# Early weight pieces and two write-back units per expert in a routed feed-forward stage

## The chip, the cores and the metric

The kernel runs on the 8 cores of one Trainium2 chip. Each core takes 2048 of the 16384 tokens with 128 neighbours on each side (2304 columns), and no core sends anything to another. The time is the device time of the slowest core, in microseconds (us). The median of three runs is 2587.81 us (2580.7 to 2590.47).

## The reference

One layer of three steps over x, of shape (2, 8192, 1024): half a routed feed-forward step, attention within a window of 128 tokens to each side, and half a feed-forward step again with the same weights.

```
x = L0_attn_x
x = x + 0.5 * ffn(layernorm(x), gate_w, expert_w)
x = x + attn(layernorm(x), Wqkv, Wout, bout)   # 16 heads of 64, rotary, window (128, 128)
x = x + 0.5 * ffn(layernorm(x), gate_w, expert_w)

def ffn(x, gate_w, expert_w):                  # 8 experts, H = 1024
    chosen = argmax(einsum('bsh,eh->bse', x, gate_w), -1)
    onehot = one_hot(chosen, 8)
    expert_out = einsum('bsh,efh->bsef', x, expert_w)
    return x + einsum('bsef,bse->bsf', expert_out, onehot)
```

The expert weights are an input like any other, and the kernel multiplies by all eight.

## The kernel before

x is kept in fast memory for the whole run as `x_sb`, features on the partitions in 8 blocks of 128, tokens along the free dimension. `emit_ffn` is called for the first and for the third step, `emit_attn` between them, with a barrier behind each.

**Before the experts.** `emit_ffn` computes mean and reciprocal deviation per token (`emit_stats`), the gate scores (`pg`), and from them a one-hot row per token, which goes to memory and comes back spread over the partitions as the masks `mkbuf`.

**The experts.** The 2304 tokens go in five chunks (index `ti`): four of 512 and one of 256. Within a chunk the loop runs over 8 experts e and, for each, 4 pieces h. A piece is a quarter of an expert's weights (two blocks of 128 features by 1024 outputs in bf16, 512 KB). Per piece: one DMA, issued by GpSimd (POOL), puts it in one of the four slots of `webuf`; one VectorE (DVE) multiplication makes `lmbuf`, the centred input `xc` times the mask; and 16 matmuls add to `pd`, which fills all 8 banks of PSUM with one chunk's result. A slot is loaded again when the matmuls of its piece are done, so a load is issued when PE finishes the piece that is four places ahead of it.

**First pass.** In the first chunk of the first step the pieces come as float32 from the input `wexpT` and are cast on the way; SyncE (SP) writes each back as bf16 to `wexp_bf` once it has landed (the semaphores w0 to w3 say so), and the slot is free only after that write too (tee0 to tee3). All later loads read `wexp_bf`.

**Between chunks.** When a chunk's last matmul is done, DVE and ScalarE (ACT) copy `pd` to `ev8` (phase 1), which frees PSUM. What is left (phase 2) is eight units, one for each block d of 128 features: `emit_phase2_d` runs four elementwise operations over the chunk's tokens in `uscr` and adds to `x_sb`. Units 0 to 3 run on DVE, 4 to 7 on POOL. They are put in the list `pending` and taken out of it during the next chunk, one at the top of each expert; those of the last chunk run at its end.

**Order.** Nothing is scheduled: each engine runs its instructions in the order in which the Python code emitted them, and semaphores join the engines. So what stands ahead of a load on POOL or ahead of an `lmbuf` on DVE delays it. The centred input of the next chunk, `xc`, is one large DVE operation at expert 6; the masks of the next chunk are issued by SP at expert 5. Every matmul, elementwise operation and DMA is issued by a helper, hence the lines L93, L104, L128 and L150 of the profile; the names of the tiles tell them apart (an f behind a name is the feed-forward stage, at the attention).

Of the kernel before, what the change touches and what calls it, by code (L numbers as in the profile page):

```python
# [9 lines left out]
BF16 = mybir.dt.bfloat16  # L10
# [147 lines left out]
def build_program(cfg: CFG, phases=("ffn0", "attn", "ffn1")):  # L158
# [8 lines left out]
    wexp_d = nc.dram_tensor("wexpT", [8, D, D], F32, kind="ExternalInput").ap()  # L167
# [6 lines left out]
    webf_d = nc.dram_tensor("wexp_bf", [8, 128, KC * D], BF16,  # L174
                            kind="Internal").ap()
# [5 lines left out]
    b = B(nc, stack)  # L181
# [110 lines left out]
    def emit_ffn(ffn_idx):  # L292
        tag = f"f{ffn_idx}"
        with ExitStack() as fs:
            sb = lambda n, sh, dt: fs.enter_context(
                nc.sbuf_tensor(n + tag, sh, dt))
            meanr = sb("meanr", [1, T], F32)
            rstdr = sb("rstdr", [1, T], F32)
            rmr = rowtmp[0:1, 0:T]
            emit_stats(tag, 0, T, meanr[:], rstdr[:], rmr)  # L300

            hrb_sb = sb("hrb", [128, T], F32)
# [98 lines left out]

            xc = sb("xc", [128, 2 * KC * 512], BF16)
            mkbuf = sb("mkbuf", [128, 2 * 8 * 512], BF16)
            webuf = sb("webuf", [128, 4 * 2048], BF16)
            lmbuf = sb("lmbuf", [128, 4 * 1024], BF16)
            ev8 = sb("ev8", [128, KC * 512], BF16)
            uscr = sb("uscr", [128, 2 * 512], F32)
            pd = fs.enter_context(nc.psum_tensor("pd" + tag, [128, 4096], F32))
            wsem = ["w0", "w1", "w2", "w3"]
            tsem = ["tee0", "tee1", "tee2", "tee3"]  # L410
            wload = [b.count[s] // 16 for s in wsem]
            wfree = [0, 0, 0, 0]
            wtee = [0, 0, 0, 0]
            lmfree = [0, 0, 0, 0]
            sidx = 0
            piece_tee = [0] * 32
            tcs = cfg.tchunks()

            x3 = x_sb[:].rearrange("p (k t) -> p k t", t=T)
# [50 lines left out]
            pending = []  # L470
            drain_w = {}
            ph2 = {"dve": 0, "pool": 0}
            for ti, (t0, w) in enumerate(tcs):
# [5 lines left out]
                for e in range(8):  # L479
                    if pending:  # L480
                        cc, eng = pending.pop(0)()
                        ph2[eng] = cc
                    if e == 5 and ti + 1 < len(tcs):
                        b.wait("sp", "dve", lm_last[(ti + 1) % 2])
                        mk_next = load_masks(ti + 1, tcs[ti + 1][0],
                                             tcs[ti + 1][1])
                    if e == 6 and ti + 1 < len(tcs):
                        xc_next = gen_xc(ti + 1, tcs[ti + 1][0], tcs[ti + 1][1])
                    for h in range(4):
                        buf = sidx % 4  # L490
                        if wfree[buf]:
                            b.wait("pool", "pe", wfree[buf])
                        if wtee[buf]:
                            b.wait("pool", tsem[buf], wtee[buf])
                        if ffn_idx == 0 and ti == 0:
                            dst = webuf[:, buf * 2048:
                                        (buf + 1) * 2048].rearrange(
                                "p (k f) -> p k f", f=1024)
                            src = wexp_d[e, h * 256:(h + 1) * 256, :].rearrange(
                                "(k p) f -> p k f", p=128)  # L500
                        else:
                            piece = e * 4 + h
                            if ffn_idx == 0:
                                b.wait("pool", tsem[piece % 4],
                                       piece_tee[piece])
                            else:
                                for ts_ in tsem:
                                    b.wait("pool", ts_, b.count[ts_])
                            dst = webuf[:, buf * 2048:(buf + 1) * 2048]
                            src = webf_d[e, :, h * 2048:(h + 1) * 2048]  # L510
                        wload[buf] += 1
                        b.dma("pool", wsem[buf], dst, src)
                        if ffn_idx == 0 and ti == 0:
                            b.wait("sp", wsem[buf], 16 * wload[buf])
                            wtee[buf] = b.dma(
                                "sp", tsem[buf],
                                webf_d[e, :, h * 2048:(h + 1) * 2048],
                                webuf[:, buf * 2048:(buf + 1) * 2048])
                            piece_tee[e * 4 + h] = wtee[buf]
                        b.wait("pe", wsem[buf], 16 * wload[buf])  # L520
                        sl2 = (e * 4 + h) % 4
                        if lmfree[sl2]:
                            b.wait("dve", "pe", lmfree[sl2])
                        b.wait("dve", "dve", xc_dve)
                        b.wait("dve", msem, mk_w)
                        lm3 = lmbuf[:, sl2 * 1024:(sl2 + 1) * 1024].rearrange(
                            "p (k f) -> p k f", f=512)
                        lmr = b.tt(
                            "dve", lm3[:, :, 0:w],
                            xc3(mp)[:, 2 * h:2 * h + 2, 0:w],  # L530
                            mkbuf[:, mp * 4096 + e * 512:
                                  mp * 4096 + e * 512 + w]
                            .unsqueeze(1).broadcast_to((128, 2, w)),
                            ALU.mult)
                        b.wait("pe", "dve", lmr)
                        pec = 0
                        for kk in range(2):
                            k = h * 2 + kk
                            first = (e == 0 and k == 0)
                            last = (e == 7 and k == 7)  # L540
                            for d in range(KC):
                                if first and d in drain_w:
                                    eng2, c2 = drain_w.pop(d)
                                    b.wait("pe", eng2, c2)
                                pec = b.mm(
                                    pd[:, d * 512: d * 512 + w],
                                    webuf[:, buf * 2048 + kk * 1024 + d * 128:
                                          buf * 2048 + kk * 1024 + (d + 1) * 128],
                                    lmbuf[:, sl2 * 1024 + kk * 512:
                                          sl2 * 1024 + kk * 512 + w],  # L550
                                    first, last)
                        lmfree[sl2] = pec
                        wfree[buf] = pec
                        sidx += 1
# [10 lines left out]
                pending = [  # L565
                    (lambda d=d, t0=t0, w=w, p1=p1, p1a=p1a:
                     emit_phase2_d(d, t0, w, p1, p1a))
                    for d in range(KC)]
# [573 lines left out]
```

How the kernel before makes its waits and increments, by code:

```python
    def emit(self, eng, fn, inc=None, n=1):  # L68
        if inc is None:
            self.ops[eng].append(fn)
            return 0
        self.count[inc] += n
        s = self.sems[inc]
        self.ops[eng].append(lambda E, fn=fn, s=s, n=n: fn(E).then_inc(s, n))
        return self.count[inc]
# [1 line left out]
    def wait(self, eng, sem, val=None):  # L77
        if val is None:
            val = self.count[sem]
        if val <= 0:
            return
        key = (eng, sem)
        if self.hw.get(key, 0) >= val:
            return
        self.hw[key] = val
        s = self.sems[sem]
        self.ops[eng].append(lambda E, s=s, v=val: E.wait_ge(s, v))
```

## Time and profile before

| | |
|---|---|
| median of three runs | 2587.81 us |
| the profiled execution, its own time | 2584.99 us |
| span of its slowest core (core 1) | 2583.4 us |
| spans of the eight cores | 2563.3 to 2583.4 us |
| mean granted TensorE clock | 0.794 to 0.799 |
| PE, DVE, ACT, POOL busy | 80%, 33%, 17%, 16% |
| matmuls of the experts (`pdf`) | 5120, 1048.7 us busy |

The span is from the first to the last instruction of core 1, and the traced execution took 1.6 us more than it. The experts' matmuls take five stretches in each feed-forward step, from 234 to 854 us and from 1986 to 2546 us; between lies the attention, and ahead of each stage the statistics and the gate. The granted clock is a share of 2.4 GHz; 0.5 is the lower level of 1.2 GHz.

### The profile page before, as it was taken

Reading aid. Unit: us, or ns where it says so; the run is one execution under the profiler, and the core shown is the slowest. Engines: PE = TensorE matmul, PEld = TensorE weight load, DVE = VectorE, ACT = ScalarE, POOL = GpSimd, SP = SyncE. Lnnn points to the kernel's source line nnn. Section 1 sums busy time; section 2 is a strip of 40 time slices with the busy share of each in tenths; the row PEclk is TensorE's granted clock in tenths of the full one; section 3 lists DMA queues with packets and bytes.
Section 4 is the critical chain, followed back from the end, with each engine's and each line's share of the span. In section 5 each row is a group of like instructions: output and inputs, shape, how many; then the busy total and the mean of one; then the engine's idle time right before and its main releaser. Section 6 shows DMA issues by size and latency. Waiting matters only on the chain.

```text
span 2583.4 us, 27883 instructions; the slowest of 8 cores (2563.3 to 2583.4 us)
## 1 busy us (share of the span) xinstructions
PE 2064.9 (80%) x9872; PEld 1036.9 (40%) x9872; DVE 856.8 (33%) x1704; ACT 448.3 (17%) x1059; POOL 401.3 (16%) x511
## 2 busy tenths in 40 slices
PE   1695768989897479968987896899595989898973
PEld 0582223434446234423433342434391434344452
DVE  1203113332323344245234424433303233333232
ACT  1300000000000105611650372155400000000000
POOL 0000111515245200000000000000000115151533
PEclk9656889999998786579567656956656999999997
DMA  7004997455456652001100200100002554444565
GB/s 185 1 1 96 183 193 181 139 147 150 132 159 196 123 130 87 1 33 66 39 33 33 72 1 33 66 1 2 32 1 58 153 148 147 139 147 139 155 188 203
DMA packets 78117, 257.60 MB, mean 100 GB/s; under 512 B 9232, under 2 KB 20496, under 8 KB 73888
## 3 DMA queue, kind: packets, MB, share of 16 engines
q0 software_dynamic: 57648, 203.28, 29.6%
q1 hardware_dynamic: 20336, 52.55, 6.7%
q8 instruction: 83, 1.36, 0.2%
q14 instruction: 50, 0.41, 0.1%
HBM read 249.27 MB, written 33.63 MB: 110 GB/s over the span
## 4 chain that ended last, share of the span: by engine, by line
PE 71%; DMA 11%; DVE 8%; issue 3%; POOL 2%; ACT 2%; SPq 1%; DVEq 0%; POOLq 0%; ACTq 0%
PE pdf L93 33%; PE pss L93 11%; PE pq L93 5%; PE pgf L93 5%; DMA webuff<-wexpT 4%; PE pspt L98 4%; PE pv L93 4%; DMA webuff<-wexp_bf 3%; PE pbf L93 3%; PE pso L93 2%; DMA wexp_bf<-webuff 2%; POOL uscrf L104 2%; SPq L150 1%; PE pba L93 1%; DVE xc_at L104 1%
## 5 line engine op out<-in xcount | busy, mean ns | idle before, releaser
L93 PE MATMUL pdf<-lmbuff,webuff 128*128 128x512 bf16 (+1 forms) x5120 | 1048.7, 368 | 156.3 <-DVE lmbuff L104 77.3
L93 PEld LDWEIGHTS pdf<-lmbuff,webuff 128*128 128x128 bf16 x5120 | 509.7, 100 | 695.1 <-issue 221.3
L104 DVE TENSOR_TENSOR lmbuff<-xcf,mkbuff 128x1024 bf16<-128x1024 bf16 (+1 forms) x320 | 216.8, 687 | 689.3 <-PE pdf L93 676.3
L150 POOL DMA_DIRECT2D webuff<-wexp_bf x288 | 154.6, 537 | 984.0 <-PE pdf L93 820.5
L125 ACT CAST ev8f<-pdf 128x1024 bf16<-128x1024 f32 (+1 forms) x20 | 17.6, 929 | 1433.5 <-PE pdf L93 1433.5
L111 DVE TENSOR_SCALAR pn_bf_at<-p_at,rc_at 128x384 bf16<-128x384 f32 x256 | 96.0, 417 | 239.7 <-PE pspt L98 238.1
L141 ACT ACTIVATE p_at<-pss,negc_at 128x384 f32<-128x384 f32 x256 | 148.0, 591 | 36.1 <-PE pss L93 35.5
L93 PE MATMUL pss<-biasq_sb,idb 128*128 128x384 bf16 x256 | 128.4, 501 | 15.4 <-DVE k_sb_at L104 15.4
L93 PE MATMUL pss<-k_sb_at,q_sb_at 64*128 64x384 bf16 x256 | 127.6, 498 | 0.0
L93 PE MATMUL pgf<-gwT_sb,x_sb 128*128 128x8 f32 x576 | 123.2, 361 | 0.0
L93 PEld LDWEIGHTS pgf<-gwT_sb,x_sb 128*128 128x128 f32 x576 | 123.0, 333 | 0.0
L125 ACT COPY pt_sb_at<-pspt 128x768 bf16<-128x768 bf16 x128 | 102.5, 801 | 98.0 <-PE pso L93 89.8
L93 PE MATMUL pq<-xc_at,wbufA_at 128*128 128x256 bf16 (+1 forms) x512 | 101.8, 354 | 18.8 <-DVE q_sb_at L104 18.8
L98 PE MATMUL pspt<-idb,pn_bf_at 128*128 128x128 bf16 x768 | 105.1, 310 | 2.7 <-ACT pt_sb_at L125 2.7
L125 ACT CAST qraw_at<-pq 128x512 bf16<-128x512 f32 x96 | 49.4, 515 | 331.9 <-PE pq L93 295.2
L93 PE MATMUL pv<-wbufA_at,xc_at 128*128 128x512 bf16 x384 | 92.2, 406 | 17.8 <-DVE x_sb L104 14.7
L93 PE MATMUL p1f<-xb_g,ones_bf 128*1 128x512 bf16 (+1 forms) x80 | 34.5, 435 | 72.6 <-ACT xq_g L141 57.1
L141 ACT ACTIVATE xq_g<-x_sb 128x512 bf16<-128x512 f32 (+1 forms) x144 | 71.5, 550 | 118.3 <-DVE outq_at L111 50.5
L98 PEld LDWEIGHTS pspt<-idb,pn_bf_at 128*128 128x128 bf16 x768 | 71.6, 138 | 42.5 <-issue 42.5
L150 POOL DMA_DIRECT2D webuff<-wexpT x32 | 22.5, 708 | 366.7 <-PE pdf L93 309.0
L93 PEld LDWEIGHTS pq<-xc_at,wbufA_at 128*128 128x128 bf16 x512 | 53.2, 105 | 61.0 <-issue 30.9
L128 DVE CAST xb_g<-x_sb 128x512 bf16<-128x512 f32 (+1 forms) x144 | 49.2, 375 | 71.4 <-DMA gwT_sb<-gwT 49.5
(120 smaller groups left out, 1577.3 us busy)
## 6 DMA issues: line engine op xcount, KB each, us to landing
webuff<-wexp_bf POOLq DMA_DIRECT2D x288, 512.0 KB, 4.8
webuff<-wexpT POOLq DMA_DIRECT2D x32, 512.0 KB, 12.6
wexp_bf<-webuff SPq DMA_DIRECT2D x32, 512.0 KB, 9.3
wbufA_at<-wqkv_bf POOLq DMA_DIRECT2D x6, 2048.0 KB, 8.4
wbufB_at<-wqkv_bf POOLq DMA_DIRECT2D x6, 2048.0 KB, 8.4
x_sb<-xT SPq DMA_DIRECT2D x8, 1152.0 KB
mkbuff<-onehot_sc SPq DMA_DIRECT2D x64, 128.0 KB, 5.0
outT<-x_sb SPq DMA_DIRECT2D x8, 1024.0 KB, 10.4
```

Source lines behind the costliest of these rows:

```text
L93: E.matmul(a, b, c, start=st, stop=sp, tile_position=tp),
L98: "pe", lambda E, a=ps, b=in_, c=ident: E.transpose(a, b, c),
L104: eng, lambda E, o=out, x=a0, y=a1, op=op: E.tensor_tensor(o, x, y, op),
L111: lambda E, o=out, x=a0, s=s1, op=op: E.tensor_scalar(o, x, s, None, op),
L125: "act", lambda E, o=out, i=in_: E.copy(o, i), inc="act")
L128: eng, lambda E, o=out, i=in_: E.tensor_copy(o, i), inc=inc)
L141: E.activation(o, i, f, bias=b, scale=s, accum_out=a),
L150: eng, lambda E, o=out, i=in_: E.dma_start(o, i), inc=sem, n=16)
```

## The change

Three things change, all in `emit_ffn`.

- The tile `webuf` and its counters are set up ahead of `emit_stats`, and a new function `issue_piece` holds the code that waits for a slot, issues the load and, in the first pass, issues SP's write to `wexp_bf`.
- The four pieces of expert 0 of the first chunk are issued by it ahead of `emit_stats`. In the loop it is called for all others.
- At the top of experts 0 to 3 a second unit is taken out of `pending`. So the eight units of a chunk run two by two during experts 0 to 3 of the next: d = 0 and 1, 2 and 3 on DVE, 4 and 5, 6 and 7 on POOL.

```diff
--- before.py
+++ after.py
@@ -297,6 +297,47 @@
             meanr = sb("meanr", [1, T], F32)
             rstdr = sb("rstdr", [1, T], F32)
             rmr = rowtmp[0:1, 0:T]
+
+            webuf = sb("webuf", [128, 4 * 2048], BF16)
+            wsem = ["w0", "w1", "w2", "w3"]
+            tsem = ["tee0", "tee1", "tee2", "tee3"]
+            wload = [b.count[s] // 16 for s in wsem]
+            wfree = [0, 0, 0, 0]
+            wtee = [0, 0, 0, 0]
+            piece_tee = [0] * 32
+
+            def issue_piece(e, h, buf, first_pass):
+                if wfree[buf]:
+                    b.wait("pool", "pe", wfree[buf])
+                if wtee[buf]:
+                    b.wait("pool", tsem[buf], wtee[buf])
+                wload[buf] += 1
+                if ffn_idx == 0 and first_pass:
+                    dst = webuf[:, buf * 2048:(buf + 1) * 2048].rearrange(
+                        "p (k f) -> p k f", f=1024)
+                    src = wexp_d[e, h * 256:(h + 1) * 256, :].rearrange(
+                        "(k p) f -> p k f", p=128)
+                    b.dma("pool", wsem[buf], dst, src)
+                    b.wait("sp", wsem[buf], 16 * wload[buf])
+                    wtee[buf] = b.dma(
+                        "sp", tsem[buf],
+                        webf_d[e, :, h * 2048:(h + 1) * 2048],
+                        webuf[:, buf * 2048:(buf + 1) * 2048])
+                    piece_tee[e * 4 + h] = wtee[buf]
+                else:
+                    piece = e * 4 + h
+                    if ffn_idx == 0:
+                        b.wait("pool", tsem[piece % 4], piece_tee[piece])
+                    else:
+                        for ts_ in tsem:
+                            b.wait("pool", ts_, b.count[ts_])
+                    b.dma("pool", wsem[buf],
+                          webuf[:, buf * 2048:(buf + 1) * 2048],
+                          webf_d[e, :, h * 2048:(h + 1) * 2048])
+
+            for h0 in range(4):
+                issue_piece(0, h0, h0, True)
+
             emit_stats(tag, 0, T, meanr[:], rstdr[:], rmr)
 
             hrb_sb = sb("hrb", [128, T], F32)
@@ -401,19 +442,12 @@
 
             xc = sb("xc", [128, 2 * KC * 512], BF16)
             mkbuf = sb("mkbuf", [128, 2 * 8 * 512], BF16)
-            webuf = sb("webuf", [128, 4 * 2048], BF16)
             lmbuf = sb("lmbuf", [128, 4 * 1024], BF16)
             ev8 = sb("ev8", [128, KC * 512], BF16)
             uscr = sb("uscr", [128, 2 * 512], F32)
             pd = fs.enter_context(nc.psum_tensor("pd" + tag, [128, 4096], F32))
-            wsem = ["w0", "w1", "w2", "w3"]
-            tsem = ["tee0", "tee1", "tee2", "tee3"]
-            wload = [b.count[s] // 16 for s in wsem]
-            wfree = [0, 0, 0, 0]
-            wtee = [0, 0, 0, 0]
             lmfree = [0, 0, 0, 0]
             sidx = 0
-            piece_tee = [0] * 32
             tcs = cfg.tchunks()
 
             x3 = x_sb[:].rearrange("p (k t) -> p k t", t=T)
@@ -480,6 +514,9 @@
                     if pending:
                         cc, eng = pending.pop(0)()
                         ph2[eng] = cc
+                    if e < 4 and pending:
+                        cc, eng = pending.pop(0)()
+                        ph2[eng] = cc
                     if e == 5 and ti + 1 < len(tcs):
                         b.wait("sp", "dve", lm_last[(ti + 1) % 2])
                         mk_next = load_masks(ti + 1, tcs[ti + 1][0],
@@ -488,35 +525,8 @@
                         xc_next = gen_xc(ti + 1, tcs[ti + 1][0], tcs[ti + 1][1])
                     for h in range(4):
                         buf = sidx % 4
-                        if wfree[buf]:
-                            b.wait("pool", "pe", wfree[buf])
-                        if wtee[buf]:
-                            b.wait("pool", tsem[buf], wtee[buf])
-                        if ffn_idx == 0 and ti == 0:
-                            dst = webuf[:, buf * 2048:
-                                        (buf + 1) * 2048].rearrange(
-                                "p (k f) -> p k f", f=1024)
-                            src = wexp_d[e, h * 256:(h + 1) * 256, :].rearrange(
-                                "(k p) f -> p k f", p=128)
-                        else:
-                            piece = e * 4 + h
-                            if ffn_idx == 0:
-                                b.wait("pool", tsem[piece % 4],
-                                       piece_tee[piece])
-                            else:
-                                for ts_ in tsem:
-                                    b.wait("pool", ts_, b.count[ts_])
-                            dst = webuf[:, buf * 2048:(buf + 1) * 2048]
-                            src = webf_d[e, :, h * 2048:(h + 1) * 2048]
-                        wload[buf] += 1
-                        b.dma("pool", wsem[buf], dst, src)
-                        if ffn_idx == 0 and ti == 0:
-                            b.wait("sp", wsem[buf], 16 * wload[buf])
-                            wtee[buf] = b.dma(
-                                "sp", tsem[buf],
-                                webf_d[e, :, h * 2048:(h + 1) * 2048],
-                                webuf[:, buf * 2048:(buf + 1) * 2048])
-                            piece_tee[e * 4 + h] = wtee[buf]
+                        if not (ti == 0 and e == 0):
+                            issue_piece(e, h, buf, ti == 0)
                         b.wait("pe", wsem[buf], 16 * wload[buf])
                         sl2 = (e * 4 + h) % 4
                         if lmfree[sl2]:
```

How the instructions stand on three engines:

DVE at the end of a chunk of the first step and the start of the next, before: `ev8f` is phase 1, the four operations on `uscrf` and `x_sb` are one unit of phase 2, and `lmbuff` is an expert's four masked inputs.

```order
62 L128 CAST ev8f<-pdf 128x1024 x2
63 L104 TENSOR_TENSOR uscrf<-x_sb,mbf 128x512
64 L104 TENSOR_TENSOR uscrf<-uscrf,ev8f 128x512
65 L104 TENSOR_TENSOR uscrf<-uscrf,hrbf 128x512
66 L104 TENSOR_TENSOR x_sb<-x_sb,uscrf 128x512
67 L104 TENSOR_TENSOR lmbuff<-xcf,mkbuff 128x1024 x4
```

The same place now:

```order
62 L128 CAST ev8f<-pdf 128x1024 x2
63 L104 TENSOR_TENSOR uscrf<-x_sb,mbf 128x512
64 L104 TENSOR_TENSOR uscrf<-uscrf,ev8f 128x512
65 L104 TENSOR_TENSOR uscrf<-uscrf,hrbf 128x512
66 L104 TENSOR_TENSOR x_sb<-x_sb,uscrf 128x512
67 L104 TENSOR_TENSOR uscrf<-x_sb,mbf 128x512
68 L104 TENSOR_TENSOR uscrf<-uscrf,ev8f 128x512
69 L104 TENSOR_TENSOR uscrf<-uscrf,hrbf 128x512
70 L104 TENSOR_TENSOR x_sb<-x_sb,uscrf 128x512
71 L104 TENSOR_TENSOR lmbuff<-xcf,mkbuff 128x1024 x4
```

Two units instead of one stand between phase 1 and the first `lmbuff` of the new chunk.

POOL in the second chunk of the first step, before (`webuff<-wexp_bf` is a load of a piece):

```order
9 L150 DMA webuff<-wexp_bf 128x2048 x16
10 L104 TENSOR_TENSOR uscrf<-x_sb,mbf 128x512
11 L104 TENSOR_TENSOR uscrf<-uscrf,ev8f 128x512
12 L104 TENSOR_TENSOR uscrf<-uscrf,hrbf 128x512
13 L104 TENSOR_TENSOR x_sb<-x_sb,uscrf 128x512
14 L150 DMA webuff<-wexp_bf 128x2048 x4
```

The same now:

```order
9 L150 DMA webuff<-wexp_bf 128x2048 x8
10 L104 TENSOR_TENSOR uscrf<-x_sb,mbf 128x512
11 L104 TENSOR_TENSOR uscrf<-uscrf,ev8f 128x512
12 L104 TENSOR_TENSOR uscrf<-uscrf,hrbf 128x512
13 L104 TENSOR_TENSOR x_sb<-x_sb,uscrf 128x512
14 L104 TENSOR_TENSOR uscrf<-x_sb,mbf 128x512
15 L104 TENSOR_TENSOR uscrf<-uscrf,ev8f 128x512
16 L104 TENSOR_TENSOR uscrf<-uscrf,hrbf 128x512
17 L104 TENSOR_TENSOR x_sb<-x_sb,uscrf 128x512
18 L150 DMA webuff<-wexp_bf 128x2048 x4
```

The units start after the loads of expert 1 instead of after those of expert 3, and eight operations instead of four stand ahead of the next load. The loads of `wexpT` ahead of row 9 are the same 32 in the same place, right behind POOL's three first loads, before and now.

SP at the start (`wexp_bf<-webuff` is the write of a piece), as a difference:

```order
 L150 DMA gwT_sb<-gwT 128x8 x8
+L150 DMA wexp_bf<-webuff 128x2048 x4
 L150 DMA onehot_sc<-onehotTf 8x2304
 L150 DMA mkbuff<-onehot_sc 128x512 x8
-L150 DMA wexp_bf<-webuff 128x2048 x20
+L150 DMA wexp_bf<-webuff 128x2048 x16
```

Four writes stand ahead of the one-hot row and the masks instead of behind them. On PE and ACT nothing moves.

## Rows read from the trace of the kernel before

**Rows 1.** The page, part 4: the chain that ended last, by engine and line

```profile
PE 71%; DMA 11%; DVE 8%; issue 3%; POOL 2%; ACT 2%; SPq 1%; DVEq 0%; POOLq 0%; ACTq 0%
```

**Rows 2.** The chain in order of time, its longest pieces: start us, us, what

```profile
2104.16 71.15 PE pdf L93 x320
...
2186.26 6.37 DMA webuff<-wexp_bf
2192.87 29.49 PE pdf L93 x128
2228.80 71.97 PE pdf L93 x320
...
2311.71 4.53 DMA webuff<-wexp_bf
2316.49 27.80 PE pdf L93 x128
2350.74 112.19 PE pdf L93 x512
```

**Rows 3.** PE's wait for loads, chunks two and three of each step: us, times, longest

```profile
PE pdf L93 <- DMA webuff<-wexp_bf: 3.2, 1, 3.2
...
PE pdf L93 <- DMA webuff<-wexp_bf: 2.1, 1, 2.1
...
PE pdf L93 <- DMA webuff<-wexp_bf: 3.8, 1, 3.8
...
PE pdf L93 <- DMA webuff<-wexp_bf: 1.9, 1, 1.9
```

**Rows 4.** Timeline, third step, start of chunk two: start, duration, operation, [idle before]

```profile
2100.33 0.69 DVE L104 TENSOR_TENSOR uscrf<-x_sb,mbf 128x512 f32<-128x512 f32 x1 [0.17 <-DVE ev8f L128]
2101.13 0.69 DVE L104 TENSOR_TENSOR uscrf<-uscrf,ev8f 128x512 f32<-128x512 f32 x1
...
2103.33 2.49 DVE L104 TENSOR_TENSOR lmbuff<-xcf,mkbuff 128x1024 bf16<-128x1024 bf16 x4
...
2104.16 21.06 PE L93 MATMUL pdf<-lmbuff,webuff 128*128 128x512 bf16 x88 [6.47 <-DVE lmbuff L104]
```

**Rows 5.** Timeline of POOL in the second chunk of the third step

```profile
2148.75 1.28 POOL L104 TENSOR_TENSOR uscrf<-x_sb,mbf 128x512 f32<-128x512 f32 x1
...
2154.40 1.25 POOL L150 DMA_DIRECT2D webuff<-wexp_bf  x2
...
2175.84 0.53 POOL L150 DMA_DIRECT2D webuff<-wexp_bf  x1 [2.93 <-PE pdf L93]
2176.38 1.28 POOL L104 TENSOR_TENSOR uscrf<-x_sb,mbf 128x512 f32<-128x512 f32 x1
2177.80 5.16 POOL L104 TENSOR_TENSOR uscrf<-uscrf,ev8f 128x512 f32<-128x512 f32 x1
```

**Rows 6.** Timeline of DVE in the same chunk

```profile
2176.20 5.75 DVE L104 TENSOR_TENSOR xcf<-x_sb,mbf 128x4096 bf16<-128x4096 f32 x1
```

**Rows 7.** Timeline of PE in the last chunk of the third step

```profile
2469.11 9.17 PE L93 MATMUL pdf<-lmbuff,webuff 128*128 128x256 bf16 x64 [6.20 <-DVE lmbuff L104]
...
2496.00 7.37 PE L93 MATMUL pdf<-lmbuff,webuff 128*128 128x256 bf16 x64 [0.28 <-DMA webuff<-wexp_bf]
2507.26 8.81 PE L93 MATMUL pdf<-lmbuff,webuff 128*128 128x256 bf16 x64 [3.90 <-DMA webuff<-wexp_bf]
...
2528.34 8.58 PE L93 MATMUL pdf<-lmbuff,webuff 128*128 128x256 bf16 x64 [4.21 <-DMA webuff<-wexp_bf]
...
2540.43 5.40 PE L93 MATMUL pdf<-lmbuff,webuff 128*128 128x256 bf16 x48 [1.15 <-DMA webuff<-wexp_bf]
```

**Rows 8.** The chain: the masks ahead of the first expert matmul, both steps

```profile
226.26 6.71 DMA mkbuff<-onehot_sc
...
1980.16 4.45 DMA mkbuff<-onehot_sc
```

**Rows 9.** Windows of the first pass: us, busy by engine, PEclk, DMA share, GB/s

```profile
237.00:240.00 3.00, 3.00 (x14) 1.23 (x12) 0.59 (x1) 0.00 (x0) 0.08 (x1) 0.91 0.01 4
```

## The prediction, made before the changed kernel ran

> **What bounds the kernel now.** I began with the page's chain: PE holds 71% of it, loads 11%, DVE 8% [rows 1]. So what matters is where PE stands still in the ten expert chunks. I call the chunks of a step one to five, and its experts e0 to e7. The chain in order of time shows whole chunks [rows 2]. In the third step chunk four is one unbroken stretch of 112.19 us: the bare price of 512 matmuls with a slow start. Chunk two takes from 2104.16 to 2192.87 + 29.49 = 2222.36, that is 118.20 us, and chunk three 115.49 us (2228.80 to 2344.29). They are 6.0 and 3.3 us above chunk four, and both are broken at one place, by a load issued late. PE waits there 3.8 and 1.9 us, and 3.2 and 2.1 us in the same chunks of the first step [rows 3]. The rest of the excess (2.2 and 1.4 us) is mostly the clock: the last 128 matmuls took 29.49 us behind the wait of 3.8 us and 27.80 behind that of 1.9 us [rows 2], so a longer wait costs 1.7 us more in slow matmuls.
>
> Why the load was late: POOL issued a load at 2175.84, then ran one phase-2 unit from 2176.38 [rows 5], and the next load went out at 2186.26 [rows 2], a block of 9.9 us. The undisturbed unit at e4 takes 5.65 us (2148.75 to the next load at 2154.40). The excess is one operation of 5.16 us, where the unit at e4 needs about 1.4 us for each of its four; it began at 2177.80 [rows 5], inside DVE's big `xc` operation of 5.75 us from 2176.20 [rows 6]. Only a 512-wide `xc` is long enough, so chunks two and three suffer and chunk four does not.
>
> Between chunks PE stands 6.47 us until the first `lmbuf` is there [rows 4].
>
> **Early issue of four pieces.** POOL's order is the same before and now in both steps, since nothing stood between its first loads and these: no gain, no loss. Only SP's order moves. Before, four writes of pieces were issued just behind the first masks and moved together with them: the masks took 6.71 us from the last issue to landing, against 4.45 us in the third step, where no writes follow [rows 8]. Now the writes go out behind x on the same queue, as soon as the pieces are there, long before the masks. That gives back 6.71 - 4.45 = 2.3 us. More would follow if these writes delayed the loads of the load-bound first pass, but between 237 and 240 us the DMA share is 0.01 [rows 9]: they were finished before the first of those loads was issued. I take -2.3 us; bounds -8 us (what four writes of 32 might hold in that pass) and +1 us (should a write slip ahead of the last of x).
>
> **DVE at a chunk's start.** The two units on top of e0 stand ahead of the `lmbuf` for which PE waits. Operations of a unit start 0.80 us apart (2100.33, 2101.13), and the last lets `lmbuf` start after 0.6 us: 3.00 us for the unit that is there today [rows 4]. A second one adds four full steps, 4 x 0.80 = 3.2 us. Nothing hides it: PE, loads and masks are all ready. Eight such starts (four in each step), each behind a 512-wide chunk: 8 x 3.2 = +25.5 us. Bounds: 24 and 28 us. The clock should add nothing, as it has already fallen in today's gap. The pair at e1 takes 6.4 us behind four `lmbuf` of 2.49 us together, which begin 0.8 us ahead of PE: it ends 8.1 us after PE's start, while PE needs 112.19 / 8 = 14.0 us and the slow start for e0: hidden. In chunk five e0 is 9.17 us long [rows 7], and the pair ends no later than there: just hidden, with at most 1 us a step to lose.
>
> **POOL in chunks two to four.** Units 4 and 5 now run behind the last load of e1, 6 and 7 behind that of e2, so the meeting with `xc` at e6 goes. Taking 3.2 + 2.2 and 2.1 + 1.4 us for the first step, as in the third, this gives back 6.0 + 3.3 + 5.4 + 3.5 = 18.2 us. In its place comes a longer block. Two units are 2 x 5.65 + 0.1 = 11.4 us, 1.5 us more than today's 9.9. The time that is there is the same: PE wanted the piece at 2192.87 - 3.8 = 2189.1, 13.3 us behind the load at 2175.84. Now the next load goes out 0.5 + 11.4 = 11.9 us behind it and lands 4.5 to 6.4 us later [rows 2], at 16.4 to 18.3 us: a wait of 3.1 to 5.0 us. By the other way, today's mean wait (3.2 + 2.1 + 3.8 + 1.9) / 4 = 2.75 us plus 1.5 us is 4.25 us. I take 4.3 us and 1.7 us for the clock: 6.0 us in each of six chunks (four is hit too now), +36 us. The net is +17.8 us. Bounds: six times the lesser pair (1.9 + 1.5 + 1.4) is 29, six times the greater (3.8 + 1.5 + 2.2) 45, so +11 to +27 us; with no wait at all it would be -18.2 us.
>
> The second block, behind e2's last load, starts about 13.9 and ends 25.3 us behind the same mark, and its load lands by 29.8 to 31.7. PE, itself delayed, wants it at 13.3 + 4.3 + 1.7 + 13.9 (half of 27.80) = 33.2: hidden, with 1.5 us to spare at worst.
>
> **POOL in chunk five.** With 256 columns an expert takes 7.37 us [rows 7], so four loaded pieces cover little. Today single blocks cost 3.90 and 4.21 us of wait at e4 and e6 and slow matmuls behind each (8.81 and 8.58 instead of 7.37), and the chunk lasts from 2469.11 to 2545.83, 76.7 us. Built anew from e0's start: e0 ends at 9.2; e1, loaded as today, at 17.7. POOL is blocked from 10.2 to 21.6, a load takes 5.2, so e2 starts at 26.9 (a wait of 9.2) and ends at 35.6. POOL issues four loads (2.2) and is blocked again from 23.8 to 35.2; e3 starts at 40.5 and ends at 49.2. e4 to e7 have no blocks: today e1 and e2 take 8.9 each (2496.00 - 2478.28 = 17.7), with waits behind DVE's units, the bare pace is 7.4, and I take 8.1: 32.4. That ends at 81.6, +4.9 us, for two steps +9.8 us. Bounds: 7.4 and 8.9 for the four give +4 and +16 us.
>
> **Sum.** 25.5 + 17.8 + 9.8 - 2.3 = +50.8 us. The profiled execution took 2585.0 us, which makes 2635.8; it lies 2.8 us below the median of 2587.8, which would make 2638.6. I take 2637 us. The likeliest case's own range, from its bounds without the outermost together, is 2622 to 2652.
>
> **Rivals.**
>
> A. The double blocks are covered and the change pays. Place: the four loaded pieces ahead of e2. It decides by the 13.3 us: block and load must fit. Then the waits at e6 go (-18.2), the single blocks' waits and slow matmuls in chunk five too (-2 x (3.9 + 4.2 + 2.6) = -21.4), and the chunk starts still cost +25.5: with -2.3 the sum is -16.4, 2569 us, not slower but faster. For it: today's single blocks hide fully at e4 and e5. Against it: 0.5 + 5.65 + 4.5 is 10.7 us, a pair must fit 5.7 us more. A unit would have to take 4.1 us. Chance 0.04.
>
> B. The pair costs no more than today's one bad meeting (its units run at their shortest, loads land in 4.5 us), and chunk five only moves its waits. Then +25.5 - 2.3, and chunk four alone is new: 2 x 4.6 (the mean of today's four) = +9.2. Sum +32.4, 2617 us. For it: today's waits differ by 1.9 us between equal blocks. Chance 0.12.
>
> C. POOL and DVE meet in another place. What rows 5 and 6 show, an operation of POOL held for 5.16 us while DVE works, would befall POOL's pair if DVE's pair of e1 (6.4 us) ran at the same time: six blocks longer by up to 6.4 us and second blocks no longer hidden, +38 us, 2674 us. Against it: DVE's pair ends 8.1 us after PE's start or earlier, and POOL's begins near 14.0 + 1.7 = 15.7 in the wide chunks and at 10.2 in chunk five. Chance 0.09. The Trainium skill has this as a rule (SBUF — State Buffer, "Who interferes with whom"): a DVE operation with two inputs in SBUF and a GpSimd operation that reads SBUF exclude each other, the first holding the port for its whole length. By that rule the e6 meeting must vanish with the move and every `lmbuf` of 0.7 us can still hold POOL once. The trace agrees with the long hold (5.16 us in an `xc` of 5.75 us).
>
> The likeliest case has 0.73, and 0.02 is left for none of these (nothing measurable).
>
> **Chances.** What a measurement tells from no change is about 0.5%, 13 us. Faster holds A, 0.03 after a little of it falls within 0.5%; same 0.03; slower the rest, 0.94. The range reaches down past B and up to half of C's surcharge: 2614 to 2660 us.
>
> **What would show it.** PE's gap at each chunk start should be 9.7 us instead of 6.5, its first operation behind eight `uscr` and `x_sb` operations. In chunks two to four one wait for a load at the start of e2, 3 to 5 us, none at e6, and no POOL operation of 5 us. Chunk four should grow from 112 to 118 us. Chunk five should show waits of about 9 and 5 us ahead of e2 and e3 and last 81 us. The masks of the first step should land in about 4.5 us. The forecast is wrong if PE's gap does not grow, or if e2 starts without a wait.

## The result, and the profile after

The changed kernel takes 2658.39 us (median of ten runs, 2653.43 to 2663.64) against 2589.14 us for the kernel before, run beside it: a ratio of 1.0275, 95% interval 1.0259 to 1.0291. That is +71 us on the 2585.0 us of the profiled execution. The forecast was +51 us, slower for the reasons given, and 20 us short. In some executions the cores of one die ran at a lower granted clock and ended later, so ratios leave the clear cases out, and where such an execution was the traced one, or fell among those timed, cores 0 to 3 alone are named below.

The profiled execution's slowest core is now core 2, with a span of 2655.0 us. The chain that ended last, by engine, as on the page:

```profile
PE 72%; DMA 10%; DVE 9%; issue 3%; ACT 2%; POOL 2%; SPq 1%; DVEq 0%; POOLq 0%; ACTq 0%
```

Shares hardly move, since 71 us are 2.7% of the span and spread over every chunk but the first of each step. One such piece is the start of chunk two of the third step [rows 4]. Timeline of DVE and PE there (start us, duration, operation, idle before and its releaser):

```profile
2137.64 2.36 DVE L128 CAST ev8f<-pdf 128x1024 bf16<-128x1024 f32 x2 [13.12 <-PE pdf L93]
2140.17 0.69 DVE L104 TENSOR_TENSOR uscrf<-x_sb,mbf 128x512 f32<-128x512 f32 x1 [0.17 <-DVE ev8f L128]
...
2143.35 0.69 DVE L104 TENSOR_TENSOR uscrf<-x_sb,mbf 128x512 f32<-128x512 f32 x1
...
2146.35 2.49 DVE L104 TENSOR_TENSOR lmbuff<-xcf,mkbuff 128x1024 bf16<-128x1024 bf16 x4
```

```profile
2147.18 29.72 PE L93 MATMUL pdf<-lmbuff,webuff 128*128 128x512 bf16 x128 [9.65 <-DVE lmbuff L104]
2180.60 84.73 PE L93 MATMUL pdf<-lmbuff,webuff 128*128 128x512 bf16 x384 [3.70 <-DMA webuff<-wexp_bf]
```

The second unit starts 3.18 us behind the first, and PE's gap is 9.65 us instead of 6.47. The wait at expert 6 is gone, and a new one of 3.70 us stands behind 128 matmuls, that is at expert 2. Timeline of POOL ahead of it [rows 5]:

```profile
2163.62 0.53 POOL L150 DMA_DIRECT2D webuff<-wexp_bf  x1 [2.92 <-PE pdf L93]
2164.17 1.28 POOL L104 TENSOR_TENSOR uscrf<-x_sb,mbf 128x512 f32<-128x512 f32 x1
...
2170.01 1.27 POOL L104 TENSOR_TENSOR uscrf<-x_sb,mbf 128x512 f32<-128x512 f32 x1
...
2175.87 1.64 POOL L150 DMA_DIRECT2D webuff<-wexp_bf  x3
```

Two units take from 2164.17 to 2175.87, 11.7 us, and the load behind them comes too late. Chunk five, the timeline of PE [rows 7]:

```profile
2534.21 8.41 PE L93 MATMUL pdf<-lmbuff,webuff 128*128 128x256 bf16 x64 [9.38 <-DVE lmbuff L104]
2543.35 7.39 PE L93 MATMUL pdf<-lmbuff,webuff 128*128 128x256 bf16 x64 [0.73 <-DVE lmbuff L104]
2559.95 9.18 PE L93 MATMUL pdf<-lmbuff,webuff 128*128 128x256 bf16 x64 [9.21 <-DMA webuff<-wexp_bf]
2572.63 7.15 PE L93 MATMUL pdf<-lmbuff,webuff 128*128 128x256 bf16 x64 [3.51 <-DMA webuff<-wexp_bf]
```

Two waits, at experts 2 and 3, as forecast.

One core is a poor measure of pieces of 3 us, so I took each chunk's length and waits from PE's timeline of all eight cores. Means in us (a chunk's length is from its first matmul to its last, without the gap ahead of it):

| | before | after | forecast for the change | measured |
|---|---|---|---|---|
| gaps at eight chunk starts, each | 6.46 (6.20 ahead of five) | 9.65 (9.38) | +25.5 | +25.5 |
| chunks two, three, four, first step | 115.6, 115.1, 112.6 | 120.2, 120.2, 120.1 | | |
| the same, third step | 115.8, 115.8, 112.7 | 118.5, 119.9, 120.1 | +17.8 together | +31.4 |
| chunk five, both steps | 77.4, 76.5 | 84.1, 82.7 | +9.8 | +12.9 |
| first pass (chunk one, first step) | 165.6 | 169.4 | -2.3 with the masks | +3.8 |
| between the steps' expert stages | 1128.1 | 1131.5 | 0 | +3.4 |

The last two rows turned out to be scatter (below). The others hold 69.8 us. PE's gap ahead of the first expert matmul went from 14.0 to 12.4 us.

### The profile page after: what moved, and what is told of

Read it like the earlier page. It is cut to its first block, busy times and chain, and to the rows that moved or that the text cites. A ratio compares the mean times of both kernels' runs of the same rounds, so it can differ in the third digit from the quotient of the medians.

```text
span 2655.0 us, 27883 instructions; the slowest of 8 cores (2641.5 to 2655.0 us)
## 1 busy us (share of the span) xinstructions
PE 2076.8 (78%) x9872; PEld 1038.7 (39%) x9872; DVE 852.5 (32%) x1704; ACT 447.9 (17%) x1059; POOL 379.5 (14%) x511
## 4 chain that ended last, share of the span: by engine, by line
PE 72%; DMA 10%; DVE 9%; issue 3%; ACT 2%; POOL 2%; SPq 1%; DVEq 0%; POOLq 0%; ACTq 0%
PE pdf L93 34%; PE pss L93 11%; PE pq L93 5%; PE pgf L93 5%; DMA webuff<-wexp_bf 4%; PE pspt L98 4%; DMA webuff<-wexpT 4%; PE pv L93 3%; PE pbf L93 3%; PE pso L93 2%; SPq L150 1%; PE pba L93 1%; DMA wexp_bf<-webuff 1%; DVE uscrf L104 1%; POOL uscrf L104 1%
## 5 line engine op out<-in xcount | busy, mean ns | idle before, releaser
L93 PE MATMUL pv<-wbufA_at,xc_at 128*128 128x512 bf16 x384 | 92.2, 406 | 17.8 <-DVE x_sb L104 14.7
```

What stands on the lines that cost most here:

```text
L93: E.matmul(a, b, c, start=st, stop=sp, tile_position=tp),
```

## The experiments

All are built from the kernel before. Unless said otherwise the edit is in the one place where a unit is taken from `pending`:

```diff
-                    if pending:
-                        cc, eng = pending.pop(0)()
-                        ph2[eng] = cc
+                    for d_ in PLAN.get(e, ()):
+                        if pending:
+                            cc, eng = pending[d_]()
+                            ph2[eng] = cc
```

and only `PLAN`, which units run at the top of which expert, is told below. The kernel before is `{0: (0,), 1: (1,), ... 7: (7,)}`. Ratios are to the kernel before on the same chip, with 95% intervals; chunk lengths are means over the eight cores of the profiled execution.

**The early issue alone**, as a difference to the changed kernel.

```diff
-                    if e < 4 and pending:
-                        cc, eng = pending.pop(0)()
-                        ph2[eng] = cc
```

> The kernel before with the early issue alone: expert 0's four pieces and their four writes ahead of the statistics, and one phase-2 unit per expert as before. Theory 1 (the prediction's term): the masks of the first step land about 2 us sooner, 2585 to 2587 us, not measurable. Theory 2: the eight-core mean of the first pass grew from 165.6 to 169.4 us in the changed kernel, and the time from the last expert matmul of the first step to the first of the third by 3.4 us; if the early issue is the cause of either, this kernel is 3 to 7 us slower than before. Theory 3: both are scatter between executions; within 0.2% of before.

Measured: 0.9998 (0.9983 to 1.0012). It does nothing to the whole that can be measured: the interval is -4.4 to +3.1 us, which has room for the forecast -2.3. The first pass took 163.8 us here, 165.6 before, and between 162 and 170 us in the profiled executions of the other kernels, none of which changes it; the stretch between the steps went from 1128 to 1131 us in the same way (for the pairs alone and the kernel with nothing beside `xc`, over cores 0 to 3). So +3.8 and +3.4 us above are scatter between executions.

The masks do land sooner, as the prediction said. The chain of core 4, the kernel before and then this one:

```profile
227.39 8.14 DMA mkbuff<-onehot_sc
224.96 3.31 DMA mkbuff<-onehot_sc
```

Over eight cores it is 7.1 us before and 3.8 us here, and PE's gap ahead of the first expert matmul is 10.8 us instead of 14.0. The 3 us are too few to be seen in the time, behind a first pass that scatters by 8.

**The pairs alone** (the changed kernel without `issue_piece`).

```diff
+                    if e < 4 and pending:
+                        cc, eng = pending.pop(0)()
+                        ph2[eng] = cc
```

> The kernel before with the pairs of phase-2 units alone, without the early issue. If the whole loss is in the pairs, +69 to +72 us, ratio 1.027 as the changed kernel. If the early issue costs 3 to 7 us, ratio 1.025. Chunks two to four should last 120 us as in the changed kernel, and the gaps at their starts 9.65 us.

Measured: 1.0272 (1.0247 to 1.0296), the whole loss. The gaps are 9.65 us as in the changed kernel. In the traced execution the wide chunks lasted 118 to 120 us on cores 0 to 3.

**DVE's pairs alone.**

```diff
+PLAN = {0: (0, 1), 1: (2, 3), 4: (4,), 5: (5,), 6: (6,), 7: (7,)}
```

> Only DVE's units run in pairs (units 0 and 1 at expert 0, 2 and 3 at expert 1); POOL's stay single at experts 4 to 7. By the prediction's term the eight gaps grow by 3.2 us and nothing else changes: +25.5 us, ratio 1.010. By the rival that the longer gap also leaves the TensorE clock low for longer (first 128 matmuls 29.4 to 30.7 us in the changed kernel, against 29.3 before), 0.5 to 1.3 us more for each of eight chunks: +30 to +36 us, ratio 1.012 to 1.014.

Measured: 1.0108 (1.0081 to 1.0134), +28 us. The gaps are 9.65 us and the chunks behind them as before (115.7, 114.9, 113.0 in the first step; 114.8, 114.2, 113.4 in the third). The term of 25.5 us stands by itself. The time alone would not exclude the rival of a longer low clock (1.012 to 1.014); the lengths of the chunks do.

**POOL's pairs alone.**

```diff
+PLAN = {0: (0,), 1: (1,), 2: (2, 4, 5), 3: (3, 6, 7)}
```

> Only POOL's units run in pairs (units 4 and 5 at expert 2, 6 and 7 at expert 3); DVE's stay single at experts 0 to 3. By the prediction's terms +17.8 in chunks two to four and +9.8 in chunk five: +28 us, ratio 1.011. By what the changed kernel's traces show (chunk length 120 of which the gap's share of clock is unknown, the removed waits worth 12.5 us over the mean of the cores instead of 18.2, chunk five +12.9): +36 to +42 us, ratio 1.014 to 1.016. If the two parts add up, this and the kernel with DVE's pairs alone sum to the kernel with both.

Measured: 1.023 (1.0187 to 1.0273), that is +59 us, from runs of 2626 to 2662 us. The traced one took 2626; cores 0 to 3 over all runs are 48 us above those of the kernel before, and the chunks of the trace hold +46 us. Wide chunks last 119.7 us over the six, chunk five 84.9 and 84.4. That is still more than both theories said (28, and 36 to 42), and the kernel had something that I overlooked: here DVE's unit of experts 2 and 3 falls on POOL's pair. Timeline of DVE and of POOL, core 0:

```profile
2140.60 2.02 DVE L104 TENSOR_TENSOR uscrf<-x_sb,mbf 128x512 f32<-128x512 f32 x1
2142.72 1.46 DVE L104 TENSOR_TENSOR uscrf<-uscrf,ev8f 128x512 f32<-128x512 f32 x1
2144.28 1.57 DVE L104 TENSOR_TENSOR uscrf<-uscrf,hrbf 128x512 f32<-128x512 f32 x1
```

```profile
2140.78 1.28 POOL L104 TENSOR_TENSOR uscrf<-x_sb,mbf 128x512 f32<-128x512 f32 x1
...
2153.50 0.59 POOL L150 DMA_DIRECT2D webuff<-wexp_bf  x1
```

DVE's operations take 1.5 to 2.0 us instead of 0.69, one after each of POOL's, and the block is 12.7 us. The wait grew to 4.9 us. So this kernel was not a clean half.

**POOL's pairs with nothing beside them.**

```diff
+PLAN = {0: (0,), 1: (1, 2), 2: (4, 5), 3: (6, 7), 5: (3,)}
```

> POOL's units in pairs at experts 2 and 3 as in the changed kernel, with no DVE unit beside them: unit 0 ahead of the first lmbuf (gap 6.46 us as before), 1 and 2 at expert 1, 3 at expert 5. By the prediction's term a wait brings 1.7 us of slow matmuls: wide chunks 112.7 + 4.1 + 1.7 = 118.5 us and +28 us in all, ratio 1.011. By what the changed kernel's traces show behind waits of 3.5 to 4.4 us (1.9 to 4.5 us of slow matmuls, 3.0 on average) the chunks last 119.8 us and the kernel takes 31 us more in wide chunks and 13 in chunk five: +44 us, ratio 1.017. POOL's block should be 11.2 us and the wait 4.1, instead of 12.7 and 4.9 where DVE's unit ran beside it.

Measured: 1.0165 (1.0138 to 1.0191), +43 us, wide chunks 119.6 us and waits 4.2 us on average, chunk five 84.4 and 83.1. The block is 11.7 us in core 0's chunk two, as in the changed kernel, not the 11.2 expected. With DVE's pairs (+28) it makes +71, the whole loss. The prediction's terms gave +27.6 for this half.

**The same with a short gap.**

```diff
+PLAN = {1: (0, 1, 2), 2: (4, 5), 3: (6, 7), 5: (3,)}
```

> The same with no DVE unit ahead of the first lmbuf: units 0, 1 and 2 at expert 1, 3 at expert 5, so the gap is 3.2 us. If the clock's share belongs to the wait at expert 2 alone, it stays 2 to 3 us there and the wide chunks last 119 to 120 us; the kernel is 25 us below the one with the gap of 6.46, ratio 1.007. If the share behind the wait came from the earlier restart at the chunk's start, the chunks last 118 us or less and the ratio is 1.002 or less.

Measured: 1.0026 (1.0012 to 1.0039). The gap is 3.21 us; wide chunks last 117.2 us (five of six; in the one behind the first pass several cores waited for a load of the chunk's first pieces). By the forecast's wording the second side wins (118 us or less), but its reason holds in small part only: against the kernel above the five chunks are 2.3 us shorter, 1.6 of it in the 128 matmuls right behind the gap, 0.5 behind the wait, where 1.8 us stay, and 0.2 in the wait itself. So the wait has its own share, and the chunk start another, which goes with the gap.

**Pairs one expert later.**

```diff
+PLAN = {0: (0, 1), 1: (2, 3), 3: (4, 5), 4: (6, 7)}
```

> The kernel with pairs (no early issue), but POOL's pairs one expert later, at experts 3 and 4. In the changed kernel a wide chunk lasts 120.1 us over the mean of the cores, 112.4 of a chunk without waits, 4.1 of wait and 3.6 of clock, where the prediction had 1.7. If the clock's share comes from having two restarts close together (chunk start and expert 2), it shrinks to about 1.7 here and the chunk lasts 118. If it belongs to the wait itself, the chunk lasts 120 again and the ratio is 1.027.

Measured: 1.0254 (1.023 to 1.0278), wide chunks 119.2 us. Nearly the same loss at another place, and nearer to the 120 us of a share that belongs to the wait than to the 118 of two restarts close together.

**A longer gap, no waits.**

```diff
+PLAN = {0: (0, 1, 2), 1: (3,), 3: (4,), 4: (5,), 5: (6,), 7: (7,)}
```

> Three DVE units (0, 1, 2) ahead of a chunk's first lmbuf, the fourth at expert 1, POOL's single at experts 3, 4, 5 and 7, so that no wide chunk has a wait for a load. The gaps should be 6.46 + 2 x 3.2 = 12.8 us: +51 us for eight. Theory 1 (a longer gap costs its length and no more): wide chunks last 113 us as with POOL's units off expert 6 and the first gap, ratio about 1.018. Theory 2 (the longer gap leaves the clock low for longer): wide chunks 114 to 116 us, ratio 1.022 or more.

Measured: 1.0165 (1.0135 to 1.0195). The gap is 12.83 us and the wide chunks last 113.1: a gap beyond 6.5 us costs its length and hardly more (0.4 us over 112.7).

**A longer block.**

```diff
+PLAN = {0: (0,), 1: (1,), 2: (2, 4, 5, 6), 3: (3,), 4: (7,)}
```

> DVE's units single at experts 0 to 3; POOL's units 4, 5 and 6 at expert 2 and 7 at expert 4. The block grows by one more unit of 5.7 us over that of POOL's pairs (wait 4.9 us over the mean of the cores). If the wait grows one for one with the block beyond the cover of 13.3 us, it is 10.5 us, and a wide chunk lasts 125 to 126 us; ratio 1.03. If the clock's share (2.5 us beside the wait with POOL's pairs alone) grows with the length of the wait, the chunk lasts 128 us or more.

Measured: 1.0363 (1.0337 to 1.039). Timeline of PE, core 2:

```profile
2277.83 30.16 PE L93 MATMUL pdf<-lmbuff,webuff 128*128 128x512 bf16 x128 [6.46 <-DVE lmbuff L104]
2319.74 80.62 PE L93 MATMUL pdf<-lmbuff,webuff 128*128 128x512 bf16 x364 [11.75 <-DMA webuff<-wexp_bf]
```

The wait is 11.8 us on average, 6.8 more than with POOL's pairs alone, and so is the block, 19.5 us against 12.7 (a unit of 5.7 us, made longer by DVE's unit beside it); the chunk lasts 126.8. Beside the wait there are 2.4 us of surcharge over a chunk of 112.7, against 2.1 there: the clock's share hardly grows with the wait.

**POOL's pair in the gap.**

```diff
+PLAN = {0: (0, 1), 1: (2, 3, 4, 5), 3: (6,), 4: (7,)}
```

> DVE's pairs as in the changed kernel; POOL's units 4 and 5 at expert 1, so that they start in the gap between chunks, 6 at expert 3 and 7 at expert 4. If a pair of POOL's costs only what four loaded pieces don't cover, this one is nearly free, since the gap is added to the cover: wide chunks 113 us, gaps 9.65, ratio 1.005 to 1.008. Rival (the shared port): POOL's pair now runs beside DVE's pair in the gap itself, and each operation of DVE waits for one of POOL's: DVE's operations 1.6 us apart instead of 0.8, as where they met in the kernel with POOL's pairs alone, so the gap grows to 14 us or more and the ratio to 1.02.

Measured: 1.0249 (1.0222 to 1.0277): the rival. The pair is covered, wide chunks last 113.0 us, but now it runs beside DVE's pair ahead of the first `lmbuf`. Timeline of DVE and of PE, core 0:

```profile
2128.79 0.69 DVE L104 TENSOR_TENSOR uscrf<-x_sb,mbf 128x512 f32<-128x512 f32 x1 [0.17 <-DVE ev8f L128]
2129.58 1.56 DVE L104 TENSOR_TENSOR uscrf<-uscrf,ev8f 128x512 f32<-128x512 f32 x1
2131.25 1.45 DVE L104 TENSOR_TENSOR uscrf<-uscrf,hrbf 128x512 f32<-128x512 f32 x1
```

```profile
2142.75 32.60 PE L93 MATMUL pdf<-lmbuff,webuff 128*128 128x512 bf16 x136 [16.59 <-DVE lmbuff L104]
```

The gap is 16.6 us instead of 9.65.

**Nothing beside `xc`.**

```diff
+PLAN = {0: (0,), 1: (1,), 2: (2,), 3: (3, 4), 4: (5,), 5: (6,), 7: (7,)}
```

> The kernel before, with POOL's units at experts 3, 4, 5 and 7, so that none is at expert 6 beside the large xc operation. By the mean over eight cores the waits there and their slow matmuls are worth 12.5 us in chunks two and three of both steps; by core 1, on which the prediction rested, 18.2 us. Expected -12 us, ratio 0.995; if the removal is worth what the prediction took, ratio 0.993. The 512-wide chunks should all last 112 to 113 us.

Measured: 1.0 (0.9981 to 1.0019). The wide chunks all last 113 us and have no wait, 10 us less in all. But the same plan holds in chunk five, where units now follow each other at 3, 4 and 5, and it grew from 77 to 81 us in each step. What one gives the other takes.

**No DVE unit ahead of the first `lmbuf`.**

```diff
+PLAN = {1: (0,), 2: (1,), 3: (2,), 4: (3, 4), 5: (5,), 6: (6,), 7: (7,)}
```

> The kernel before, with DVE's four units moved from experts 0 to 3 to experts 1 to 4; POOL's stay at 4 to 7. If every unit ahead of a chunk's first lmbuf is on the critical path, the eight gaps shrink from 6.46 to about 3.4 us: -24 us, ratio 0.991; with the clock kept up over so short a gap up to -14 us more (8 x 1.7), ratio 0.985. Rival: with the unit gone something else is late at the chunk's start (phase 1 on ACT, masks), and the gap stays above 5 us: ratio 0.996 or more.

Measured: 0.9887 (0.9862 to 0.9912), -29 us. The gap is 3.21 us.

**Chunk five's units all on DVE**, at the experts of the kernel before.

```diff
-            def emit_phase2_d(d, t0, w, p1cnt, p1acnt):
-                eng = "dve" if d < 4 else "pool"
+            def emit_phase2_d(d, t0, w, p1cnt, p1acnt, eng=None):
+                eng = eng or ("dve" if d < 4 else "pool")
...
+                            cc, eng = pending[d_]("dve" if c5 else None)
```

`c5` is true in chunk five.

> The kernel before, with all eight units that run in chunk five (256 columns) on DVE, one per expert, so that no elementwise work stands between POOL's loads there. If POOL's blocks cause the waits in chunk five, it shrinks from 77 to about 64 us in each step (the pace of experts 1 and 2 before, 7.8 us): -24 to -28 us, ratio 0.990. Rival: chunk five is bound by the rate of the loads themselves, and it stays above 72 us: ratio 0.996 or more.

Measured: 0.9949 (0.9929 to 0.9969), -13 us. Chunk five lasts 70.5 and 68.0 us: half of what I expected. POOL's blocks are gone and waits for loads of 1 to 2 us remain in most cores, so below 70 us the loads probably set the pace; no run tests that.

**The version that beats both.**

```diff
+PLAN = {1: (0, 1, 4), 2: (2, 3), 3: (5,), 4: (6,), 5: (7,)}
+PLAN5 = {1: (0, 1), 2: (2,), 3: (3,), 4: (4,), 5: (5,), 6: (6,), 7: (7,)}
```

`PLAN5` holds in chunk five, where all units run on DVE.

> The three together: DVE's units at experts 1 (two), 1 and 2 (two), POOL's at 1, 3, 4 and 5, and chunk five's units all on DVE, two at expert 1 and one at each of the others. If the three parts add up: -24 - 12.5 - 26 = -62 us, ratio 0.976. If POOL and DVE, now side by side at experts 1 and 2, hold each other up, a wait for a load appears at expert 1 or 2 and the ratio is 0.985 or more.

Measured: 0.9799 (0.9769 to 0.9829), 2535.0 us against 2586.5 for the kernel before. The 52 us are the sum of the three parts as they measured (29, 10 and 13), 10 us less than was expected of them. Timeline of PE in its slowest core:

```profile
2184.30 112.35 PE L93 MATMUL pdf<-lmbuff,webuff 128*128 128x512 bf16 x512 [3.21 <-DVE lmbuff L104]
2299.86 112.35 PE L93 MATMUL pdf<-lmbuff,webuff 128*128 128x512 bf16 x512 [3.21 <-DVE lmbuff L104]
```

Chunks without a break, 3.21 us apart, and a chunk five of 69 us. POOL's first unit starts in the gap, behind phase 1, and no unit of DVE stands ahead of the first `lmbuf`.

## Why the prediction was right and wrong

**Direction and mechanisms: right.** The chunk starts (+25.5 us forecast, 25.5 in the trace, +28 with DVE's pairs alone, interval 21 to 35; the forecast's own 8 x 3.2 is 25.6), the place of the new wait, its size (4.3 us forecast, 4.2 on average), the second block hidden in all but a few wide chunks, the two waits of chunk five (9.2 and 4.9 forecast, 8.6 and 4.2 on average), the masks that land sooner, and POOL's order unchanged by the early issue.

**Wrong in size: "POOL in chunks two to four", +17.8 us forecast, +31.4 measured.** This term is the step that failed: two numbers in it were off.

First, what goes. I valued the meeting with `xc` at 18.2 us in core 1, the slowest, whose waits were 3.8 and 3.2 us in one chunk of each step [rows 3]. Most cores waited about 2 us, though the longer wait is not core 1's alone (3.6 us in core 6 in the same chunk). The same view of core 4 in chunk two of the third step:

```profile
PE pdf L93 <- DMA webuff<-wexp_bf: 2.0, 1, 2.0
```

Over eight cores the excess of chunks two and three over four was 11.7 us, and the kernel with nothing beside `xc` bears it out (10 us). That is 6.5 us of the miss. A wait of 2 us also brings hardly any slow matmuls: behind the 30 waits below 2.5 us in the eight cores' wide chunks the stretch that followed, 27.79 us for 128 matmuls, took 0.1 us above the bare pace (0.216 us a matmul).

Second, what comes. I took 1.7 us of slow matmuls behind the new wait, from one wait of core 1. In the changed kernel the six cores whose traces hold every matmul record had 36 such waits of over 3 us, and the matmuls behind them took 2.4 us above that pace on average, at most 2.95. (Counted over the records of all eight cores it looks like up to 4.5 us, as in one expectation above, because cores 0 and 6 lack some 2% of their matmul records.) Windows show the difference (busy by engine, then granted clock, DMA share, GB/s), the kernel before from right behind its wait of 3.75 us:

```profile
2193.00:2196.00 3.00, 3.00 (x9) 1.07 (x8) 0.00 (x0) 0.00 (x0) 2.43 (x2) 0.57 0.53 212
2196.00:2199.00 3.00, 3.00 (x13) 1.27 (x12) 0.36 (x1) 0.00 (x0) 0.29 (x1) 0.87 0.00 0
```

and the changed kernel from its restart at 2439.01 behind 3.65 us of wait:

```profile
2439.00:2442.00 3.00, 2.99 (x8) 1.04 (x9) 0.00 (x0) 0.00 (x0) 2.59 (x3) 0.50 0.99 371
2442.00:2445.00 3.00, 3.00 (x9) 1.08 (x8) 0.00 (x0) 0.00 (x0) 2.69 (x3) 0.55 0.04 14
2445.00:2448.00 3.00, 3.00 (x15) 1.37 (x14) 1.03 (x1) 0.00 (x0) 2.86 (x3) 1.00 0.00 0
```

In the first the clock is still high at the restart and low for 3.4 us from 0.5 us behind it; in the second it is low already and stays so for some 5.6 us. Both kinds are in the changed kernel. These are windows of its core 2, the first two in chunk two of the third step (the end of the wait, then behind the restart at 2180.60), the third from the end of the wait ahead of 2439.01:

```profile
2178.00:2180.50 2.50, 0.00 (x0) 0.00 (x0) 0.00 (x0) 0.00 (x0) 2.34 (x3) 1.00 0.92 310
2182.00:2185.00 3.00, 3.00 (x9) 1.08 (x8) 0.00 (x0) 0.00 (x0) 2.57 (x4) 0.50 0.54 206
2437.90:2439.00 1.10, 0.00 (x0) 0.02 (x1) 0.00 (x0) 0.00 (x0) 1.08 (x1) 0.50 1.01 413
```

Of the 36 waits, 29 are like the second: the clock had fallen 1 to 4 us ahead of the restart, and the matmuls took 1.5 to 2.95 us above the pace. Behind 5, all in chunk two of the third step, it fell some 1 us after the restart and they took 1.8 us, which is the prediction's 1.7; behind 2 it did not fall (0.1 us). So the one wait that the term was taken from was of the cheaper kind.

A chunk costs 7.2 us more than an undisturbed one, not 6.0: 4.2 of wait, 2.4 behind it and 0.6 more in the 128 matmuls at the chunk's start, which the prediction had at nothing. That is 7.1 us of the miss for six chunks. Both together are the 13.6.

**Chunk five**, +9.8 forecast, +12.9 measured: over eight cores the two waits are 1.3 us shorter than forecast, experts 0 to 2 took 0.7 us more, and experts 4 to 7 took 34.9 us instead of 32.4 (34.0 in core 2, from 2580.74 on). The last is the number that failed.

**The early issue**, -2.3 us forecast, -0.5 measured with an interval of -4.4 to +3.1. The place was right: over eight cores the masks of the first step land in 7.1 us before, 6.8 with the pairs alone, 5.4 in the changed kernel and 3.8 with the early issue alone, so the writes beside them did hold them up [rows 8]. The changed kernel's slowest core, with 6.39 us, shows little of it. Whether the first pass keeps the gain is not shown.

**Clock at the chunk starts**: that the longer gap would add nothing holds nearly (gap 12.83 us, chunk 113.1, against 113.0 with a gap of 6.46 and no waits either).

**Rival C** named a real mechanism in the wrong place. In the changed kernel the pairs of DVE and POOL do not meet; where I made them meet, DVE's operations took 1.57 us for 0.69 and a gap of 9.65 became 16.6. What the Trainium skill says of it (SBUF — State Buffer, "Who interferes with whom") agrees with these traces: one of the two holds the other up for a whole operation. Rivals A and B did not occur.

**What stays open.** The experiments exclude a gap beyond 6.5 us and a wait beyond 4.9 us as the cause of longer slow stretches, and the place of the wait within the chunk changes little (119.2 against 119.8 us in the changed kernel). The cost of a restart goes with the moment at which the clock falls, ahead of it or behind it; what sets that moment, and where the 0.6 us at the chunk start comes from, is not settled.

## What to carry to other kernels

A unit of work that an engine does on the side has a price that depends on what is queued behind it: on the engine that issues loads it is free up to the cover that the loaded buffers give, and every microsecond beyond it is paid in full and with slow matmuls on top, so here two small blocks were better than one large. The first thing queued behind a drain of PSUM should be what the matmuls wait for, not leftovers of the last chunk. And where a term is a wait of a few microseconds, take it from all cores: the slowest one need not have the typical wait, before the change or after it. A sum over matmuls needs a check that the trace has all of them.

## What the runs showed of the hardware that I had not expected

- In slow matmuls the 30 waits of PE below 2.5 us cost 0.1 us each in the kernel before, its waits above 3 us 1.8 us each (four, in the six cores with all matmul records), those above 3 us in the changed kernel 1.5 to 2.95 us in 34 of 36 cases, and waits of 11.8 us on average hardly more than those of 4.9 (2.1 and 1.9 us).
- Elementwise operations of DVE and POOL of the same kind, both with two operands in SBUF, take turns one by one: 0.69 us becomes 1.57 on DVE, 1.27 becomes 1.53 on POOL.
- The same load-bound first pass took between 162 and 170 us (mean of eight cores) in executions of kernels that are equal there.
